# An attention-and-experts block: weight tiles split two steps ahead instead of three, the shift on GpSimd, the router interleaved, the routing's tables in PSUM

## The chip, the cores and the metric

One NeuronCore of one Trainium2 chip runs the whole block. The metric is the device time of one execution in microseconds (us). Engines: TensorE (PE; its weight loads are PEld), VectorE (DVE), ScalarE (ACT), GpSimd (POOL) and SyncE (SP), which issues the transfers.

## The reference, cut to what matters

Two batches of 512 tokens with 256 features go through an attention block that needs no softmax over pairs (running sums instead), and then through 16 routed experts and one shared one.

```python
h = _layernorm(x, axis=-1) * (1 + ca) + sa
x = x + ga * _L0_attn_ref(h, ...)       # exp, cumsum, product with q, cumsum, product with k, the same again with k and v
h = _layernorm(x, axis=-1) * (1 + cb) + sb
scores = jax.nn.softmax(x @ gate_w.T, axis=-1)
topk_w, topk_ids = lax.top_k(scores, TOP_K)                 # 6 of 16
topk_w = topk_w / (topk_w.sum(-1, keepdims=True) + 1e-20)
...                                     # out = sum over experts of c_e * (silu(x @ g.T) * (x @ u.T)) @ w2.T
x = x + gb * _L0_ffn_ref(h, ...)
```

Inside the attention the input is normalised a second time before the projections q, k, v.

## The kernel before, in words

Every product keeps float32 accuracy by three passes: weights and data are each split into a rounded high part and the low rest, and PE adds high·high, low·high and high·low (`three_pass`, L401: `high_passes` at L389 and L390, `low_pass` at L398).

The first part, the head, is an order written out by hand in `HEAD` (L66): groups of products named by batch and kind (z = transposed input, q, qa, k, ka, v, x = transposed result, n = transposed normalised result, router). Batch 0 goes through the whole attention there, batch 1 as far as qa. The second normalisation of a batch (index 1) is a chain over three engines: DVE takes the moments (`moments`, L799), POOL raises the variance to the power -1/2 (`inverse_std`, L282, L285 and L287), DVE multiplies minus the mean by it (`shift`, L844, L848), and ACT normalises with both (`normalize`, L623, L628); for batch 0 DVE takes two of the four tiles itself (L854).

The second part walks 25 weight tiles (3 of the shared expert, 22 of the routed ones) twice, once for each batch: 50 steps. In step s PE makes the products g and u of tile s (`up_g`, `up_u`, L521 and L527), ACT takes silu of g (L704), DVE multiplies u by the routing weight (L1061, not for the shared tiles) and by silu (L1066), ACT rounds the result (`act_high`, L710), DVE takes the rest (`act_low`, L1073), and three steps later (`LAG`) PE does `down` with it. A weight tile comes by a transfer into `stage`; ACT rounds it to `wh` (`weight_high`, L602, L608) and POOL takes `wl`, the rest (`weight_low`, L290, L293). Both are done `LEAD` = 3 steps before PE needs the tile, in the ring of 6 places: tile s + 3 in step s, right behind silu(s) on ACT. A place in the ring is free when `down` of the tile six before it is done (L607), for tile s + 3 the `down` that PE does at the end of step s.

Batch 1's running sums, its products with keys and values, its normalisation, routing and expert weights lie between these steps, by the table `SLOT` (L74) and the dictionary `late` (L1168): ACT and DVE do a piece behind the silu or the activations of a step. `inverse_std(2, 3)` (L371) is POOL's part of batch 1's last normalisation, behind the weight tile of step 18; `normalize_late` (L997, L854) is DVE's.

The router's products (L506) give 16 logits per token; DVE takes softmax and the six largest (`route_shift`, `route_top`), and `route_rest` (L1037) finds what remains without these (`rest`, L1041), subtracts (`comb`, L1043), and scales to sum one (L1045 to L1051). PE turns `comb` (group cT, L511), ACT copies it to `crow` (L680), a transfer writes it to memory, and SP's `cwide` transfers (L252) spread each row over the partitions for L1061. Step 3 is the first that needs one. The first weight tile is written out apart (L555 to L563): g's high passes, the router, g's low pass, then u.

Small tables of the modulation are also DVE's (`gate`, L1109; L1147).

Of the kernel before, what the change touches and what calls it, by code (L numbers as in the profile page):

```python
# [27 lines left out]
ALU = mybir.AluOpType  # L28
ACT = mybir.ActivationFunctionType
AX = mybir.AxisListType  # L30

P = 128
# [22 lines left out]
LEAD = 3  # L55
# [26 lines left out]
def adaln_block(nc, a):  # L82
    ctx = ExitStack()
    with ctx:
# [45 lines left out]
        rest = sb("rest", [P, NT, E + 2])  # L130
# [36 lines left out]
        shift_ready, q_high, mk_full, mod_taken = (sem(n) for n in ("shift_ready", "q_high", "mk_full", "mod_taken"))  # L167
        group_done, group_out = sem("group_done"), sem("group_out")
# [41 lines left out]
        def parts(name):  # L210

            return (name[:-1], int(name[-1])) if name[-1].isdigit() else (name, 0)

# [58 lines left out]
        def _(pool):  # L272
# [9 lines left out]
            def inverse_std(ln, nth, t):  # L282

                pool.wait_ge(var_ready[ln], nth)
                mark(pool.tensor_scalar(var_eps[:, ln, t], mv[:, ln, t, 1], LN_EPS, None, ALU.add))  # L285
                settle()
                pool.tensor_tensor(rstd[:, ln, t], var_eps[:, ln, t], neg_half[:, 0:t.stop - t.start],  # L287
                                   ALU.pow).then_inc(rstd_ready[ln], 1)

# [51 lines left out]
            for name in ("qa", "v", "ka"):  # L341
                proj_low(PROJ[name])
            inverse_std(1, 2, of_batch[1])
# [12 lines left out]
            weight_low(2, 2)  # L356
# [25 lines left out]
        def _(pe):  # L382
# [166 lines left out]
            for g in HEAD[:-1]:  # L549
                group(*g)  # L550
                if g == (0, "k1"):
# [3 lines left out]
            w = [slice(COL_G + k * P, COL_G + (k + 1) * P) for k in range(KD)]  # L555
            first_h, first_l = [wh[:, 0, c] for c in w], [wl[:, 0, c] for c in w]
            pe.wait_ge(wl_ready, 1)
            high_passes(g_ps[0][:], first_h, first_l, [hh[0][:, k, :] for k in range(KD)], True,
                        [(group_out, OUT[0, f"n{k}"]) for k in range(KD)])
            group(*HEAD[-1])  # L560
            low_pass(g_ps[0][:], first_h, [hl[0][:, k, :] for k in range(KD)], True,
                     [(h_split, k + 1) for k in range(KD)]).then_inc(g_done, 1)
            up_u(0, 0, 0)  # L563
# [33 lines left out]
        def _(act):  # L597
# [12 lines left out]
            def proj_high(j, chunks=range(KD)):  # L610
                act.wait_ge(aw_in[j], 16)
                if j in NORMED:
                    act.wait_ge(vec_in, 16)
                    for k in chunks:
# [5 lines left out]
                if KD - 1 in chunks:  # L620
                    ins.then_inc(awh_ready, 1)
# [9 lines left out]
            def out_of(b, name):  # L631
# [3 lines left out]
                if kind in ("z", "n", "q"):  # L635
# [15 lines left out]
                    ins = act.activation(high, src[:], function, **affine)  # L651
                    if kind == "q":
                        ins.then_inc(q_high, 1)
                        if b == 0 and m:
                            act.wait_ge(q_split, KD)
                        if b:
                            act.wait_ge(awl_ready, len(PROJ))
# [68 lines left out]
            proj_high(PROJ["v"], [0])  # L726
            act.wait_ge(biases_ready, 1)
            out_of(0, "q0")
            proj_high(PROJ["v"], [1])
            out_of(0, "q1")  # L730
# [62 lines left out]
        def _(dve):  # L793
# [49 lines left out]

            def shift(b):  # L844

                t = slice(b * NT, (b + 1) * NT)
                dve.wait_ge(rstd_ready[1], b + 1)
                dve.scalar_tensor_tensor(out=neg_mean[:, t], in0=mv[:, 1, t, 0], scalar=-1.0, in1=rstd[:, 1, t],  # L848
                                         op0=ALU.mult, op1=ALU.mult).then_inc(shift_ready, 1)
# [242 lines left out]
            shift(0)  # L1092
# [41 lines left out]
            shift(1)  # L1134
# [106 lines left out]
```

## Time and profile before

| | us |
|---|---|
| median of 3 timed runs (305.51 to 308.58) | 307.27 |
| the profiled execution's own time | 304.54 |
| its span, first to last instruction | 302.7 |
| busy: PE / DVE / ACT / POOL | 274.4 / 203.2 / 145.8 / 131.0 |

A row of the timeline gives start, duration, engine, line, operation, output and inputs, and in brackets how long the engine was idle before it and what released it. A duration contains the time for which an instruction that has been issued waits for a port. A row of the waits sums up, for a line of one engine, its idle time by releaser. PEclk is the TensorE clock that was granted (1.00 is 2.4 GHz, 0.50 is 1.2 GHz).

### The profile page before, as it was taken

The page shows a single profiled execution, that of the slowest core. Times are in us where ns is not written, and L with a number is a line of the kernel's source. Part 1 is how long each engine was busy: PE and PEld are TensorE (multiplying, and loading weights), DVE is VectorE, ACT ScalarE, POOL GpSimd, SP SyncE. Part 2 cuts the span into 40 slices and gives each one's busy share as a digit, 9 for nine tenths or more (in the row PEclk, how much of TensorE's full clock was granted, in tenths as well). Part 3 has the DMA queues.
Part 4 walks back from the last instruction along what each step waited for, and adds up shares of the span by engine and source line. Part 5 has one row for each costly group of instructions (what it writes and reads, how often), then busy time and mean ns, then how long its engine had stood idle before and what let it go on. Part 6 is the DMA issues. An engine that isn't in the chain of part 4 may idle for free.

```text
span 302.7 us, 3758 instructions
## 1 busy us (share of the span) xinstructions
PE 274.4 (91%) x1180; PEld 217.4 (72%) x1180; DVE 203.2 (67%) x345; ACT 145.8 (48%) x231; POOL 131.0 (43%) x96
## 2 busy tenths in 40 slices
PE   3989859489999979998997999999999999999995
PEld 2867638367787747886884888777888888888883
DVE  2995989964989988999557455735544455445552
ACT  4474854434524468653551646553455444554320
POOL 1456686651444454643344233442444334443300
PEclk9979778977999999999997999999999999999999
DMA  7940021100158445355354143255455544554101
GB/s 238 396 184 2 0 53 52 52 0 3 52 148 229 148 129 165 92 174 168 94 174 144 58 147 96 75 164 193 144 168 173 159 148 140 159 173 139 53 3 69
DMA packets 18353, 37.53 MB, mean 124 GB/s; under 512 B 2944, under 2 KB 4736, under 8 KB 18208
## 3 DMA queue, kind: packets, MB, share of 16 engines
q1 hardware_dynamic: 17424, 35.95, 37.8%
q10 hardware_dynamic: 912, 1.38, 1.4%
q8 instruction: 8, 0.13, 0.2%
q14 instruction: 9, 0.07, 0.1%
HBM read 36.20 MB, written 1.11 MB: 123 GB/s over the span
## 4 chain that ended last, share of the span: by engine, by line
PE 59%; DVE 24%; issue 6%; ACT 5%; DMA 3%; POOL 2%; SPq 0%; DVEq 0%; ACTq 0%; POOLq 0%
PE bank L389 19%; PE bank L398 19%; PE bank L390 18%; DVE run L929 3%; DVE qkv L938 2%; DVE run L927 2%; DVE bank L1061 1%; DMA xtok<-in_x 1%; DVE act_l L1073 1%; DVE bank L1066 1%; DMA cwide<-crows 1%; DVE xtok L854 1%; PE bank L506 1%; DVE run L886 1%; DVE comb L1043 1%
## 5 line engine op out<-in xcount | busy, mean ns | idle before, releaser
L293 POOL TENSOR_TENSOR wl<-stage,wh 128x768 fp32r<-128x768 f32 x50 | 94.4, 1888 | 124.5 <-ACT wh L608 124.5
L389 PE MATMUL bank<-hh,wh 128*128 128x512 f32 x200 | 81.1, 406 | 1.2 <-ACT hh L651 0.7
L390 PE MATMUL bank<-hh,wl 128*128 128x512 f32 x200 | 80.1, 401 | 0.0
L608 ACT ACTIVATE wh<-stage 128x768 fp32r<-128x768 f32 x50 | 42.2, 846 | 69.2 <-PE bank L398 69.0
L398 PE MATMUL bank<-hl,wh 128*128 128x512 f32 x200 | 64.1, 403 | 0.0
L1073 DVE TENSOR_TENSOR act_l<-bank,act_h 128x512 fp32r<-128x512 f32 x50 | 34.2, 683 | 38.4 <-ACT act_h L710 38.3
L710 ACT ACTIVATE act_h<-bank 128x512 fp32r<-128x512 f32 x50 | 29.4, 587 | 37.9 <-DVE bank L1066 37.2
L1061 DVE TENSOR_TENSOR bank<-bank,cwide 128x512 f32<-128x512 f32 x44 | 30.6, 696 | 25.0 <-PE bank L398 23.7
L389 PEld LDWEIGHTS bank<-hh,wh 128*128 128x128 f32 x200 | 38.4, 192 | 11.0 <-ACT hf L659 1.0
L398 PEld LDWEIGHTS bank<-hl,wh 128*128 128x128 f32 x200 | 38.2, 191 | 9.2
L390 PEld LDWEIGHTS bank<-hh,wl 128*128 128x128 f32 x200 | 38.3, 192 | 8.7
L1066 DVE TENSOR_TENSOR bank<-sg,bank 128x512 f32<-128x512 f32 x50 | 34.8, 696 | 7.9 <-DVEq L1063 3.3
L389 PE MATMUL bank<-act_h,wh 128*128 128x512 f32 x100 | 39.4, 394 | 0.7 <-DVE xT L1083 0.7
L390 PE MATMUL bank<-act_h,wl 128*128 128x512 f32 x100 | 39.4, 394 | 0.0
L398 PE MATMUL bank<-act_l,wh 128*128 128x512 f32 x100 | 38.9, 389 | 0.0
L704 ACT ACTIVATE sg<-bank 128x512 f32<-128x512 f32 x50 | 29.8, 597 | 6.2 <-PE bank L398 5.1
L389 PEld LDWEIGHTS bank<-act_h,wh 128*128 128x128 f32 x100 | 18.8, 188 | 5.7 <-DVE xT L1083 1.2
L398 PEld LDWEIGHTS bank<-act_l,wh 128*128 128x128 f32 x100 | 18.8, 188 | 4.3
L390 PEld LDWEIGHTS bank<-act_h,wl 128*128 128x128 f32 x100 | 18.8, 188 | 4.3
L886 DVE RECIPROCAL run<-run 128x256 f32<-128x256 f32 x8 | 13.9, 1741 | 0.0
L929 DVE RECIPROCAL run<-run 128x512 f32<-128x512 f32 x4 | 13.4, 3354 | 0.1
L300 POOL TENSOR_TENSOR qkv<-qkv,ew 128x512 f32<-128x512 f32 x8 | 10.2, 1281 | 6.0 <-ACT ew L670 5.9
(136 smaller groups left out, 293.2 us busy)
## 6 DMA issues: line engine op xcount, KB each, us to landing
stage<-in_tiles SPq DMA_DIRECT2D x50, 384.0 KB, 3.3
cwide<-crows SPq DMA_DIRECT2D x40, 128.0 KB, 3.5
cwide<-crows SPq DMA_DIRECT2D x8, 224.0 KB, 3.4
cwide<-crows SPq DMA_DIRECT2D x8, 192.0 KB, 3.4
qkv<-in_aw SPq DMA_DIRECT2D x5, 256.0 KB, 5.5
cwide<-crows SPq DMA_DIRECT2D x8, 160.0 KB, 3.4
xT<-in_xT SPq DMA_DIRECT2D x1, 1024.0 KB, 10.4
outT<-xT ACTq DMA_DIRECT2D x4, 256.0 KB, 2.5
```

What stands on the lines that cost most here:

```text
L293: pool.tensor_tensor(wl[:, r % RING, :], stage[:, r % STAGE, 0:WCOLS], wh[:, r % RING, 0:WCOLS], ALU.subtract).then_inc(wl_ready, 1)
L389: pe.matmul(out, wts_h[k], x_h[k], start=first and k == 0, stop=False)
L390: pe.matmul(out, wts_l[k], x_h[k], start=False, stop=False)
L398: ins = pe.matmul(out, wts_h[k], x_l[k], start=False, stop=last and k == n - 1)
L608: act.activation(wh[:, r % RING, :], stage[:, r % STAGE, :], ACT.Copy).then_inc(wh_ready, 1)
L704: act.activation(sg[:, r % 2, :], g_ps[r % 2][:], ACT.Silu).then_inc(silu_done, 1)
L710: act.activation(act_h[:, r % 3, :], u_ps[r % len(u_ps)][:], ACT.Copy).then_inc(acth_ready, 1)
L886: last[m] = mark(dve.reciprocal(run[:, m, c], run[:, m, c]))
L929: dve.reciprocal(run[:, m, :], run[:, m, :]).then_inc(inverted, 1)
L1061: dve.tensor_tensor(u, u, cwide[:, r % CWIDE, :], ALU.mult).then_inc(weighted, 1)
L1066: dve.tensor_tensor(u, sg[:, r % 2, :], u, ALU.mult).then_inc(act_ready, 1)
L1073: dve.tensor_tensor(act_l[:, r % 3, :], u_ps[r % len(u_ps)][:], act_h[:, r % 3, :], ALU.subtract).then_inc(actl_ready, 1)
```

## The change

`LEAD` becomes 2: ACT and POOL prepare tile s + 2 in step s, only tiles 0 and 1 in the head, and tile 2 in step 0. `shift` is gone: DVE multiplies the mean by -1 right behind the moments, and POOL multiplies by the inverse deviation behind `inverse_std`; for batch 1 this stands ahead of two of POOL's projection splits. On ACT the two halves of the rounding of v's weights move behind q1's high half. The first tile's g and u high passes come together, ahead of the router, whose eight products alternate with the four low passes. `rest` and the difference (`chosen`) lie in PSUM bank 7 instead of SBUF; `comb` is written only at the end.

```diff
-LEAD = 3
+LEAD = 2
...
-        rest = sb("rest", [P, NT, E + 2])
...
+        rest = side_ps[:, 0:NT * (E + 2)].rearrange("p (t e) -> p t e", t=NT)
+        chosen = side_ps[:, D:D + NT * E].rearrange("p (t e) -> p t e", t=NT)
...
                 pool.tensor_tensor(rstd[:, ln, t], var_eps[:, ln, t], neg_half[:, 0:t.stop - t.start],
                                    ALU.pow).then_inc(rstd_ready[ln], 1)
+                if ln == 1:
+                    pool.wait_ge(neg_mean_ready, nth)
+                    pool.wait_ge(rstd_ready[1], nth)
+                    pool.tensor_tensor(neg_mean[:, t], neg_mean[:, t], rstd[:, 1, t], ALU.mult).then_inc(shift_ready, 1)
...
-            for name in ("qa", "v", "ka"):
+            proj_low(PROJ["qa"])
+            inverse_std(1, 2, of_batch[1])
+            for name in ("v", "ka"):
                 proj_low(PROJ[name])
-            inverse_std(1, 2, of_batch[1])
...
-            weight_low(2, 2)
...
             pe.wait_ge(wl_ready, 1)
-            high_passes(g_ps[0][:], first_h, first_l, [hh[0][:, k, :] for k in range(KD)], True,
-                        [(group_out, OUT[0, f"n{k}"]) for k in range(KD)])
-            group(*HEAD[-1])
-            low_pass(g_ps[0][:], first_h, [hl[0][:, k, :] for k in range(KD)], True,
-                     [(h_split, k + 1) for k in range(KD)]).then_inc(g_done, 1)
-            up_u(0, 0, 0)
+            for k, high in enumerate(((group_out, OUT[0, "n0"]), (n_high, 1))):
+                pe.wait_ge(*high)
+                for out, w_h, w_l, _ in first_tile:
+                    high_passes(out, w_h[k:k + 1], w_l[k:k + 1], [hh[0][:, k, :]], k == 0)
...
+            for t in range(NT):
+                for k in range(KD):
+                    ins = pe.matmul(out_router[:, t * E:(t + 1) * E], hf[:, k, t * P:(t + 1) * P], wgate[:, k, :],
+                                    start=k == 0, stop=k == KD - 1)
...
+                out, w_h, _, done = first_tile[t // KD]
+                k = t % KD
+                pe.wait_ge(h_split, k + 1)
+                ins = pe.matmul(out, w_h[k], hl[0][:, k, :], start=False, stop=k == KD - 1)
...
                     if kind == "q":
                         ins.then_inc(q_high, 1)
                         if b == 0 and m:
+                            proj_high(PROJ["v"])
                             act.wait_ge(q_split, KD)
...
+                if ln == 1:
+                    tiles = slice(b * NT, (b + 1) * NT)
+                    dve.wait_ge(var_ready[1], b + 1)
+                    dve.tensor_scalar(neg_mean[:, tiles], mv[:, 1, tiles, 0], -1.0, None,
+                                      ALU.mult).then_inc(neg_mean_ready, 1)
...
-                mark(dve.tensor_tensor(comb[:], p, rest[:, :, 0:E], ALU.subtract))
-                settle()
-                mark(dve.tensor_reduce(small[:, 3, :], comb[:], AX.X, ALU.add))
+                mark(dve.tensor_tensor(chosen, p, rest[:, :, 0:E], ALU.subtract))
+                settle()
+                mark(dve.tensor_reduce(small[:, 3, :], chosen, AX.X, ALU.add))
...
-                dve.tensor_tensor(comb[:], comb[:], wide(small[:, 5, :]), ALU.mult).then_inc(comb_ready, 1)
+                dve.tensor_tensor(comb[:], chosen, wide(small[:, 5, :]), ALU.mult).then_inc(comb_ready, 1)
...
-            shift(0)
+            dve.wait_ge(rstd_ready[1], 1)
...
-            shift(1)
```

How the order changes, first on POOL in the head, before (`awl` is the low part of a projection's weights, `hf` and `sg` hold q, k and v's scaled weights; `wl` is the low part of a weight tile):

```order
L285 TENSOR_SCALAR var_eps<-mv 128x4
L287 TENSOR_TENSOR rstd<-var_eps,neg_half 128x4
L313 TENSOR_TENSOR awl<-qkv1,awh 128x512
L313 TENSOR_TENSOR awl<-sg,awh 128x512
L313 TENSOR_TENSOR awl<-qkv1,awh 128x512
L285 TENSOR_SCALAR var_eps<-mv 128x4
L287 TENSOR_TENSOR rstd<-var_eps,neg_half 128x4
L300 TENSOR_TENSOR qkv0<-qkv0,ew 128x512 x2
```

and now:

```order
L288 TENSOR_SCALAR var_eps<-mv 128x4
L290 TENSOR_TENSOR rstd<-var_eps,neg_half 128x4
L320 TENSOR_TENSOR awl<-qkv1,awh 128x512
L288 TENSOR_SCALAR var_eps<-mv 128x4
L290 TENSOR_TENSOR rstd<-var_eps,neg_half 128x4
L295 TENSOR_TENSOR neg_mean<-neg_mean,rstd 128x4
L320 TENSOR_TENSOR awl<-sg,awh 128x512
L320 TENSOR_TENSOR awl<-qkv1,awh 128x512
```

Batch 1's inverse deviation and its shift stand ahead of the splits of v and ka.

On PE at the first weight tile (bank0 is g, bank2 is u, bank3 the router), before:

```order
L476 MATMUL bank7<-ident,xtok 128x128 x4
L389 MATMUL bank0<-hh0,wh 128x512
L390 MATMUL bank0<-hh0,wl 128x512
L389 MATMUL bank0<-hh0,wh 128x512
L390 MATMUL bank0<-hh0,wl 128x512
L506 MATMUL bank3<-wgate,hf 128x16 x8
L398 MATMUL bank0<-hl0,wh 128x512 x2
```

and now, from the second k on:

```order
L396 MATMUL bank0<-hh0,wh 128x512
L397 MATMUL bank0<-hh0,wl 128x512
L396 MATMUL bank2<-hh0,wh 128x512
L397 MATMUL bank2<-hh0,wl 128x512
L576 MATMUL bank3<-wgate,hf 128x16 x2
L583 MATMUL bank0<-hl0,wh 128x512
L576 MATMUL bank3<-wgate,hf 128x16 x2
L583 MATMUL bank0<-hl0,wh 128x512
L576 MATMUL bank3<-wgate,hf 128x16 x2
L583 MATMUL bank2<-hl0,wh 128x512
L576 MATMUL bank3<-wgate,hf 128x16 x2
L583 MATMUL bank2<-hl0,wh 128x512
```

Three low passes now stand between the first and the last product of the router, and u's high passes ahead of it.

## Rows read from the trace of the kernel before

**Rows 1.** The page, costliest groups: ACT's roundings of weight tiles (busy, mean ns | idle before, releaser).

```profile
L608 ACT ACTIVATE wh<-stage 128x768 fp32r<-128x768 f32 x50 | 42.2, 846 | 69.2 <-PE bank L398 69.0
```

**Rows 2.** The waits of PE from 66 us on: us in total, times, longest.

```profile
PE bank L476 <- DVE xtok L854: 2.1, 2, 1.5
PE bank L398 <- DVE mxl L814: 1.2, 1, 1.2
PE bank L498 <- DVE xT L921: 0.8, 1, 0.8
...
PE bank L389 <- DVE xT L1083: 0.7, 1, 0.7
...
PE bank L511 <- DVE comb L1051: 0.4, 1, 0.4
```

**Rows 3.** The timeline: batch 1's shift in the head.

```profile
28.32 1.23 DVE L848 SCALAR_TENSOR_TENSOR neg_mean<-mv,rstd 128x4 f32<-128x4 f32 x1 [2.89 <-POOL rstd L287]
```

**Rows 4.** The timeline around the second gate's table, at the end of batch 0's keys.

```profile
42.67 0.60 ACT L690 ACTIVATE mxh<-bank 128x512 fp32r<-128x512 f32 x1 [0.71 <-DVE bank L944]
43.26 1.83 POOL L293 TENSOR_TENSOR wl<-stage,wh 128x768 fp32r<-128x768 f32 x1
...
43.91 1.21 DVE L1147 TENSOR_SCALAR modT<-modT 128x4 f32<-128x4 f32 x1
...
45.88 1.22 DVE L927 TENSOR_TENSOR_SCAN run<-ew,bank 128x512 f32<-128x512 f32 x1 [0.23 <-ACT ew L670]
45.98 1.28 POOL L300 TENSOR_TENSOR qkv<-qkv,ew 128x512 f32<-128x512 f32 x1 [0.89 <-ACT ew L670]
```

**Rows 5.** The timeline from the router to the first use of its weights.

```profile
69.15 1.85 PE L506 MATMUL bank<-wgate,hf 128*128 128x16 f32 x16
...
74.78 1.84 POOL L293 TENSOR_TENSOR wl<-stage,wh 128x768 fp32r<-128x768 f32 x1 [6.85 <-ACT wh L608]
...
77.14 0.40 PE L389 MATMUL bank<-hh,wh 128*128 128x512 f32 x1
...
77.38 1.89 DVE L1043 TENSOR_TENSOR comb<-prob,rest 128x64 f32<-128x64 f32 x1
...
81.34 0.60 PE L511 MATMUL bank<-ident,comb 128*16 128x128 f32 x4
...
82.61 0.58 ACT L680 ACTIVATE crow<-bank 16x512 f32<-16x512 f32 x1
...
89.14 0.70 DVE L1061 TENSOR_TENSOR bank<-bank,cwide 128x512 f32<-128x512 f32 x1 [1.23 <-DMA cwide<-crows]
```

**Rows 6.** Windows, PE alone: us, PE busy (matmuls), granted clock, DMA share, GB/s.

```profile
158.00:160.00 2.00, 2.00 (x11) 1.00 0.06 19
...
162.00:164.00 2.00, 0.62 (x2) 0.78 0.27 71
164.00:166.00 2.00, 2.00 (x6) 0.50 0.65 195
```

**Rows 7.** The timeline at PE's step 6, and DVE's product of step 13.

```profile
92.39 0.69 DVE L892 TENSOR_TENSOR run<-run,qkv 128x512 f32<-128x512 f32 x1
...
92.57 2.24 POOL L293 TENSOR_TENSOR wl<-stage,wh 128x768 fp32r<-128x768 f32 x1 [4.97 <-ACT wh L608]
...
92.92 0.40 PE L389 MATMUL bank<-hh,wh 128*128 128x512 f32 x1
...
135.03 1.74 DVE L892 TENSOR_TENSOR run<-run,qkv 128x512 f32<-128x512 f32 x1
```

**Rows 8.** The timeline of batch 1's last normalisation, steps 18 and 19.

```profile
157.19 1.85 POOL L293 TENSOR_TENSOR wl<-stage,wh 128x768 fp32r<-128x768 f32 x1 [2.33 <-ACT wh L608]
...
159.32 1.04 POOL L287 TENSOR_TENSOR rstd<-var_eps,neg_half 128x4 f32<-128x4 f32 x1
...
160.39 2.93 DVE L854 TENSOR_SCALAR xtok<-xtok,mv,rstd 128x256 f32<-128x256 f32 x4 [4.07 <-POOL rstd L287]
...
163.38 0.47 PE L476 MATMUL bank<-ident,xtok 128*128 128x128 f32 x1 [1.55 <-DVE xtok L854]
```

More of the change, by code:

```diff
@@ L167, in adaln_block @@
         shift_ready, q_high, mk_full, mod_taken = (sem(n) for n in ("shift_ready", "q_high", "mk_full", "mod_taken"))
+        neg_mean_ready, n_high = sem("neg_mean_ready"), sem("n_high")
         group_done, group_out = sem("group_done"), sem("group_out")
@@ L553, in _ @@
                     modulation(["sb", "cb", "gb"], wmod_in, bank[0])
-            w = [slice(COL_G + k * P, COL_G + (k + 1) * P) for k in range(KD)]
-            first_h, first_l = [wh[:, 0, c] for c in w], [wl[:, 0, c] for c in w]
+            first_tile = [(out[0][:], [wh[:, 0, col + k * P:col + (k + 1) * P] for k in range(KD)],
+                           [wl[:, 0, col + k * P:col + (k + 1) * P] for k in range(KD)], done)
+                          for out, col, done in ((g_ps, COL_G, g_done), (u_ps, COL_U, u_done))]
             pe.wait_ge(wl_ready, 1)
-            high_passes(g_ps[0][:], first_h, first_l, [hh[0][:, k, :] for k in range(KD)], True,
-                        [(group_out, OUT[0, f"n{k}"]) for k in range(KD)])
-            group(*HEAD[-1])
-            low_pass(g_ps[0][:], first_h, [hl[0][:, k, :] for k in range(KD)], True,
-                     [(h_split, k + 1) for k in range(KD)]).then_inc(g_done, 1)
-            up_u(0, 0, 0)
+            for k, high in enumerate(((group_out, OUT[0, "n0"]), (n_high, 1))):
+                pe.wait_ge(*high)
+                for out, w_h, w_l, _ in first_tile:
+                    high_passes(out, w_h[k:k + 1], w_l[k:k + 1], [hh[0][:, k, :]], k == 0)
+            pe.wait_ge(gate_in, 16)
+            pe.wait_ge(group_out, OUT[0, "n1"])
+            pe.wait_ge(h_split, 1)
+            out_router = group_bank(0, "router")
+            for t in range(NT):
+                for k in range(KD):
+                    ins = pe.matmul(out_router[:, t * E:(t + 1) * E], hf[:, k, t * P:(t + 1) * P], wgate[:, k, :],
+                                    start=k == 0, stop=k == KD - 1)
+                if t == NT - 1:
+                    ins.then_inc(group_done, 1)
+                out, w_h, _, done = first_tile[t // KD]
+                k = t % KD
+                pe.wait_ge(h_split, k + 1)
+                ins = pe.matmul(out, w_h[k], hl[0][:, k, :], start=False, stop=k == KD - 1)
+                if k == KD - 1:
+                    ins.then_inc(done, 1)
             pe.wait_ge(group_out, OUT[0, "router"])
@@ L608, in weight_high, with proj_high @@
                 act.activation(wh[:, r % RING, :], stage[:, r % STAGE, :], ACT.Copy).then_inc(wh_ready, 1)
-            def proj_high(j, chunks=range(KD)):
+            def proj_high(j):
                 act.wait_ge(aw_in[j], 16)
@@ L613, in proj_high @@
                     act.wait_ge(vec_in, 16)
-                    for k in chunks:
+                    for k in range(KD):
                         c = slice(k * D, (k + 1) * D)
@@ L619, in proj_high @@
                     ins = act.activation(awh[:, j].rearrange("p k c -> p (k c)"), aw[:, j, :], ACT.Copy)
-                if KD - 1 in chunks:
-                    ins.then_inc(awh_ready, 1)
+                ins.then_inc(awh_ready, 1)
             def normalize(b, tiles):
@@ L651, in out_of @@
                     ins = act.activation(high, src[:], function, **affine)
+                    if kind == "n" and b == 0 and m:
+                        ins.then_inc(n_high, 1)
                     if kind == "q":
@@ L725, in _ @@
             proj_high(PROJ["qa"])
-            proj_high(PROJ["v"], [0])
             act.wait_ge(biases_ready, 1)
-            out_of(0, "q0")
-            proj_high(PROJ["v"], [1])
-            out_of(0, "q1")
+            for m in range(KD):
+                out_of(0, f"q{m}")
             proj_high(PROJ["ka"])
@@ L842, in ln1 @@
                 moments(1, b)
[L844 to L849, printed above, removed]
             def normalize(ln, b, tiles, done, src=None):
```

## The prediction

> **What bounds the kernel now.** I read the page's engine shares and groups first, then PE's waits, then the timeline at each of them. PE is busy for 274.4 of 302.7 us, so the 50 steps go at PE's pace and only three things can shorten them: its waits, the stretches in which it runs at half clock, and the head before the first step. From 66 us on PE's waits are short: 2.1 us for batch 1's last normalisation, 1.2 for the low part of its keys, 0.8 for its attention output, 0.7 for the last sum of batch 0, 0.4 for `comb` [rows 2]. The head is a chain that goes through DVE, ACT and POOL by turns.
>
> Two things are to be seen beside that. ACT stood idle for 69.0 us ahead of `wh` because a place in the ring was not yet free: it waited for PE's `down` [rows 1]. And some tiny instructions of DVE last as long as the POOL instruction beside them: L1147 on 128x4 elements takes 1.21 us and ends with POOL's `wl` (43.26 + 1.83 = 45.09) [rows 4]; L1043 on 128x64 takes 1.89 us [rows 5]. Such an instruction waits until POOL's is over.
>
> **The change part by part.** The sum is made against the profiled execution (span 302.7, its own time 304.54, so 1.84 around the span). The timed runs have a median of 307.27, 2.7 above it; I set the difference against the median.
>
> *The shift on POOL, and the order of the head.* L848 for batch 1 waited 2.89 us for POOL's power and then took 1.23 us, and DVE's next running sum stood behind it [rows 3]. Now DVE goes on as soon as the exponential is there, and POOL's power comes ahead of two splits. What DVE puts in its place, 128x4 times -1, and POOL's product on 128x4 are an estimate of 0.2 us each (POOL's power on 128x4 takes 1.04 [rows 8]). The running sums should come about 1.3 us earlier, so the rounded keys of L690 at 41.4 instead of 42.67 [rows 4]; bounds 0 (POOL's splits of v block the small instructions of the first gate instead) and 2.0.
>
> This gain I expect to be lost at once. Behind the keys DVE has five tiny instructions, L1147 and the gate, then the running sum L927 at 45.88, which until now waited only for the exponential [rows 4]. All five work in SBUF alone. Until now they ended in the gap of 0.9 us between POOL's `wl` (45.09) and its product L300 (45.98) [rows 4]. `wl` moves less than the exponential does, as it stands behind a split that waits for ACT's rounding of a weight tile: I put it at 42.7 to 44.55, the product at 44.7. The gap shrinks to some 0.15 us, and the rest of the gate waits for the product, 1.28 us: 44.7 + 1.3 + 0.3 = 46.3 for L927. That is +0.4. If the gate still slips in, L927 comes at 44.5 to 45.3, -0.6 to -1.4. I take +0.4, by L1147's own row.
>
> The Trainium skill ("SBUF — State Buffer", section "Who interferes with whom") says that VectorE and GpSimd share a pair of ports as a lock, and that the order of issue decides who blocks. By it alone the gate's first waiting instruction could go first each time and the head keep its 1.3 us. The row of L1147 agrees that a whole POOL instruction is waited for; no row shows who wins when both wait.
>
> *The router interleaved.* Three low passes stand between the router's first and last product; with u's high passes ahead, the logits come later by about 0.8 us (the router starts at about 69.3 instead of 69.15 [rows 5], plus three products at 2.0/11 = 0.18 to 0.23 [rows 6]). PE's own work is the same, and this part would save PE the waits between the passes. But PE can't use that:
>
> *LEAD = 2 at the start.* Tile 2 is now prepared in step 0, behind the router, softmax and silu(0) on ACT, in the place where tile 3 was: POOL at 74.78 [rows 5] + 0.8, so ready at 77.4. PE, which began tile 2 at 77.14 [rows 5], would be there at about 74.9 (router and low passes over at 72.0, then 12 products of tile 1 at up to 0.23), stands still for 2.6 us, and begins at 77.5: +0.4. Whether the clock falls behind this stop is open. After 2 us in which PE was busy for 0.62, it was granted 0.50, and 6 products took the time of 11 [rows 6]; some 3 us of that cost 1.3 us. So PE comes to cT +0.4 to +1.7 late.
>
> *PSUM tables, batch 0.* L1061 takes 0.70 for 512 elements [rows 5], so L1043 with 64 can't need more once nothing blocks it; I put it at 0.25, an estimate, and `comb` is ready 1.6 us earlier. If an operand in PSUM doesn't free it, the 0.65 below and the 0.4 for batch 1 are not won. The earlier `comb` alone gains nothing: cT stood behind step 3's g on PE and ran at 81.34 [rows 5]. But DVE's next product, ACT's rounding behind it and `wh` come earlier, so that `crow` starts when cT ends, at 81.95, instead of 82.61 [rows 5]: -0.65. With PE's lateness, `crow` and the first use of the weights (L1061, 89.14 [rows 5]) move by -0.25 to +1.1. I take +0.5, the middle.
>
> *LEAD = 2 in steps 3 to 8.* DVE runs two steps behind PE here, ACT is tied to it, and so is the preparation: POOL's `wl` from 92.57 to 94.81 now makes the tile that PE wants at 92.92 [rows 7]: 1.9 us of waiting. But PE waits for DVE at the end of this stretch anyway, 1.2 us for the keys' low part [rows 2]; DVE's chain sets the end, and the wait is only taken earlier. I take 0; bounds 0 and +1.9.
>
> *LEAD = 2 from step 9 on.* The place in the ring is free long before, ACT need not wait for `down`, and `wl` starts some 2.3 us earlier in each step. PE never waits for a tile before or after. What it gives is on POOL and DVE:
> - Batch 1's attention output, 0.8 us of waiting [rows 2]: DVE's product at 135.03 took 1.74 us beside `wl` [rows 7], about 1.05 of it blocked, and is free now; another of the same chain may be hit in its place, up to 1.85. I take -0.3; bounds -0.8 and +0.7.
> - Batch 1's normalisation. POOL waited 2.33 us for ACT ahead of `wl` at 157.19, and the power at 159.32 stood behind it; DVE had waited 4.07 us for the power; its four tiles took 2.93 us, the last of them blocked by the next `wl`, and PE's last transpose came at 163.38 [rows 8]. All of this comes 2.2 us earlier. Gone are PE's 2.1 us of waits [rows 2] and the half clock behind them (6 products in 2 us instead of 11 for about 3 us: 1.3 us [rows 6]). I take -3.3; bounds -2.1 (the clock falls all the same) and -3.8 (the fourth tile isn't blocked).
> - Batch 1's `comb`: -0.4; the last sum of batch 0, which stood behind an ACT rounding that no longer waits for `down`: -0.7 [rows 2].
>
> **Sum:** +0.4 + 0.5 + 0 - 0.3 - 3.3 - 0.4 - 0.7 = -3.8 us: span 298.9, own time 300.7, and against the median 307.27 - 3.8 = 303.5.
>
> **The rivals.**
> *A, what is won late is paid early.* PE's stop at tile 2 lets the clock fall (`crow` +1.1), the waits of steps 6 and 7 come on top (+1.9 bound), and the clock falls at the normalisation too (-2.1). 0.4 + 1.1 + 1.9 - 0.3 - 2.1 - 1.1 = -0.1: 307.2, no change. For it: the tiles are really late by the rows; against it: DVE's chain hides the second.
> *B, the gate slips in.* The head keeps its 1.3 us instead of losing 0.4, and the clock holds at tile 2 (-0.25): -3.8 - 1.7 - 0.75 = -6.3: 301.0. By the skill's rule on issue order this is what comes out; the trace doesn't decide it.
> *C, slower.* In steps 3 to 6 DVE's product with two inputs in SBUF begins just ahead of POOL's `wl`: 92.39 against 92.57 [rows 7]. ACT's chain to `wh` starts at the same instruction of DVE as the product's. If ACT gets there 0.2 us sooner, the product is blocked for the whole `wl`, 1.85 us, in each of four steps: +7.4, and all of it on the chain that ends at step 8. -3.8 + 7.4 = +3.6: 310.9. It decides from a lead of 0.2 us on; against it: neither ACT's nor DVE's order within these steps is touched.
>
> **How the numbers follow.** Chances: forecast 0.55, A 0.23, B 0.13, C 0.09. The forecast's own range is 301.8 to 306.3, by the bounds at tile 2 (-0.75, +0.6), at the attention output (-0.5, +1.0) and at the normalisation (-0.5, +1.2). The range that should hold 8 times in 10 reaches to B with its bounds below and past A above: 299.8 to 308.0. A change of 1% (3.1 us, to 304.2 or 310.3) is about what a measurement of this kernel can tell from none: faster by over 1% are B and seven tenths of the forecast, 0.13 + 0.39 = 0.52; within 1% are A and the rest of the forecast, 0.39; slower is C, 0.09.
>
> **What would show it.** Right: POOL's power of step 18 directly behind a `wl` that starts near 155, and PE's transposes without the long wait; ACT's idle time ahead of `wh` far below 69 us; L1043 at a quarter of a microsecond; PE waiting for POOL's `wl` ahead of tile 2 and of tiles 6 and 7, a wait that doesn't occur before. One of the gate's small instructions stretched to a microsecond beside POOL's product. Wrong: PE's waits for `wl` in later steps too, or the keys' low part later than the first use of the weights explains; then `LEAD` costs more than the normalisation gives. Wrong the other way: the keys' running sum ahead of 45 us.

## The result, and the profile after

The changed kernel takes 297.21 us (median of 4 runs) beside 306.59 for the kernel before in the same session: a ratio of 0.965, interval 0.954 to 0.976, some 9.4 us. The ratios here, and the times in the table of the experiments, leave out runs in a slow state, over 1.5% above the fastest of their kernel (here one of 299.75 us). The forecast was 303.5 and the range 299.8 to 308.0. The profiled execution went from 304.54 (span 302.7) to 297.43 (span 295.5), 7.1 us.

What the forecast named is there to be read. The page's groups on ACT (busy, mean ns | idle before, releaser), first one from before, then two of the changed kernel:

```profile
L710 ACT ACTIVATE act_h<-bank 128x512 fp32r<-128x512 f32 x50 | 29.4, 587 | 37.9 <-DVE bank L1066 37.2
```

```profile
L734 ACT ACTIVATE act_h<-bank 128x512 fp32r<-128x512 f32 x50 | 30.0, 599 | 83.1 <-DVE bank L1086 76.5
...
L630 ACT ACTIVATE wh<-stage 128x768 fp32r<-128x768 f32 x50 | 42.1, 842 | 0.0
```

The 69 us that ACT stood idle ahead of `wh` [rows 1] are gone. Most of them now lie ahead of `act_h`, where ACT waits for DVE (83.1 us beside 37.9), and ahead of `sg`, silu's result (20.7 beside 6.2): the idle time of the engine has mostly changed its place. PE's waits from 66 us on (us in total, times, longest), to be held against [rows 2]:

```profile
PE bank L396 <- POOL wl L300: 3.8, 3, 2.3
PE bank L505 <- DVE xT L941: 1.0, 1, 1.0
PE bank L396 <- ACT hh L672: 0.7, 1, 0.7
PE bank L396 <- ACT ew L694: 0.5, 1, 0.5
PE bank L483 <- DVE xtok L874: 0.5, 1, 0.5
```

The waits for `wl` are new; that for batch 1's normalisation is 0.5 instead of 2.1, that for the low part of the keys 0.2 instead of 1.2. `comb` and the last sum of batch 0 no longer appear. Around tile 2 the timeline shows (start, us), as in [rows 5]:

```profile
75.70 3.68 POOL L300 TENSOR_TENSOR wl<-stage,wh 128x768 fp32r<-128x768 f32 x2 [7.62 <-ACT wh L630]
...
77.56 0.50 PE L396 MATMUL bank<-hh,wh 128*128 128x512 f32 x1 [2.32 <-POOL wl L300]
77.60 0.23 DVE L1063 TENSOR_TENSOR bank<-prob,bank 128x64 f32<-128x64 f32 x1
...
78.12 1.29 DVE L1067 TENSOR_SCALAR small<-small 128x4 f32<-128x4 f32 x1
```

PE stands still for 2.32 us (2.6 was forecast) and begins at 77.56 (77.5). The subtraction takes 0.23 us instead of 1.89, but the next instruction with both ends in SBUF, L1067, is held by POOL's `wl` in its place. At the normalisation of batch 1, as in [rows 8]:

```profile
155.41 1.84 POOL L300 TENSOR_TENSOR wl<-stage,wh 128x768 fp32r<-128x768 f32 x1 [1.77 <-ACT wh L630]
...
157.53 1.04 POOL L290 TENSOR_TENSOR rstd<-var_eps,neg_half 128x4 f32<-128x4 f32 x1
...
158.60 2.90 DVE L874 TENSOR_SCALAR xtok<-xtok,mv,rstd 128x256 f32<-128x256 f32 x4 [1.75 <-POOL rstd L290]
...
161.56 0.33 PE L483 MATMUL bank<-ident,xtok 128*128 128x128 f32 x1 [0.46 <-DVE xtok L874]
```

The power comes 1.8 us earlier and the last transpose too; the granted clock now stays at 1.00 where it fell to 0.50 [rows 6].

What nobody looked for shows in the long loop, where neither kernel waits. Windows of PE (us, PE busy with the number of products, granted clock, DMA share, GB/s), first before, then after:

```profile
240.00:280.00 40.00, 40.00 (x173) 1.00 0.50 157
```

```profile
240.00:280.00 40.00, 40.00 (x178) 1.00 0.48 151
```

The same 40 us at the same full clock hold five products more. The timeline of PE gives the reason, before and after:

```profile
252.84 0.40 PE L389 MATMUL bank<-hh,wh 128*128 128x512 f32 x1
...
257.03 0.40 PE L389 MATMUL bank<-hh,wh 128*128 128x512 f32 x1
```

```profile
252.17 0.39 PE L396 MATMUL bank<-hh,wh 128*128 128x512 f32 x1
...
256.25 0.39 PE L396 MATMUL bank<-hh,wh 128*128 128x512 f32 x1
```

From the first product of a step to that of the next, 18 products later, it takes 4.19 us before and 4.08 after: 0.233 and 0.227 us for a product. By the page, the instructions of ACT, DVE and POOL keep their mean durations (`wh` 846 and 842 ns, `act_l` 683 and 684, `wl` 1888 and 1905), so it is not one clock for all that differs.

### The profile page after: what moved, and what is told of

The parts are those of the page before. It is cut to its first block, busy times and chain, and to the rows that moved or that the text cites. A ratio compares the mean times of both kernels' runs of the same rounds, so it can differ in the third digit from the quotient of the medians.

```text
span 295.5 us, 3761 instructions
## 1 busy us (share of the span) xinstructions
PE 271.7 (92%) x1180; PEld 218.8 (74%) x1180; DVE 203.2 (69%) x345; ACT 144.9 (49%) x231; POOL 132.4 (45%) x98
## 3 DMA queue, kind: packets, MB, share of 16 engines
q10 hardware_dynamic: 912, 1.38, 1.4%
## 4 chain that ended last, share of the span: by engine, by line
PE 58%; DVE 18%; issue 7%; POOL 5%; DMA 5%; ACT 3%; SPq 1%; DVEq 0%; ACTq 0%; POOLq 0%
PE bank L396 17%; PE bank L397 17%; PE bank L405 17%; POOL wl L300 3%; DMA cwide<-crows 3%; PE bank L418 2%; DVE run L906 2%; DVE bank L1081 2%; DVE qkv L958 2%; DMA wmod<-in_wmod 2%; PE bank L433 1%; DVE act_l L1093 1%; DVE run L949 1%; DVE qkv L917 1%; DVE xT L1103 1%
## 5 line engine op out<-in xcount | busy, mean ns | idle before, releaser
L300 POOL TENSOR_TENSOR wl<-stage,wh 128x768 fp32r<-128x768 f32 x50 | 95.2, 1905 | 116.6 <-ACT wh L630 116.6
L396 PE MATMUL bank<-hh,wh 128*128 128x512 f32 x200 | 79.9, 400 | 4.4 <-POOL wl L300 3.8
L397 PE MATMUL bank<-hh,wl 128*128 128x512 f32 x200 | 78.5, 392 | 0.0
L734 ACT ACTIVATE act_h<-bank 128x512 fp32r<-128x512 f32 x50 | 30.0, 599 | 83.1 <-DVE bank L1086 76.5
L405 PE MATMUL bank<-hl,wh 128*128 128x512 f32 x196 | 61.0, 393 | 0.0
L1081 DVE TENSOR_TENSOR bank<-bank,cwide 128x512 f32<-128x512 f32 x44 | 30.7, 697 | 36.0 <-PE bank L405 31.4
L405 PEld LDWEIGHTS bank<-hl,wh 128*128 128x128 f32 x196 | 37.1, 189 | 7.9
L728 ACT ACTIVATE sg<-bank 128x512 f32<-128x512 f32 x50 | 29.8, 596 | 20.7 <-PE bank L405 20.7
```

Source lines behind the costliest of these rows:

```text
L300: pool.tensor_tensor(wl[:, r % RING, :], stage[:, r % STAGE, 0:WCOLS], wh[:, r % RING, 0:WCOLS], ALU.subtract).then_inc(wl_ready, 1)
L396: pe.matmul(out, wts_h[k], x_h[k], start=first and k == 0, stop=False)
L397: pe.matmul(out, wts_l[k], x_h[k], start=False, stop=False)
L405: ins = pe.matmul(out, wts_h[k], x_l[k], start=False, stop=last and k == n - 1)
L728: act.activation(sg[:, r % 2, :], g_ps[r % 2][:], ACT.Silu).then_inc(silu_done, 1)
L734: act.activation(act_h[:, r % 3, :], u_ps[r % len(u_ps)][:], ACT.Copy).then_inc(acth_ready, 1)
```

## The experiments

The change does one thing that its diff does not say. The tensors of SBUF stand one behind the other in the order in which they are declared. With `rest` in PSUM, 288 bytes of each partition are gone, and everything behind it stands 288 bytes lower: `wh` at 153280 instead of 153568, and with it `wl`, `act_h` and `act_l`. `hh`, which PE streams against `wh`, is declared earlier and stays at 118464. (These places are worked out from the declared sizes.) The distance from `hh` to `wh` is 34816 bytes after the change, which is 136 times 256, and 35104 before, 32 more than 137 times 256.

The table has all kernels that were run. "Off" is that distance beyond a multiple of 256. "Step" is the start of one step's first product to the next in the loop. "Stretch" runs from the first product of step 0 to the first of the last step, in the profiled execution. "Time" is the median. The times come from several sessions, in which the kernel before had medians of 304.9 to 306.7 us.

| kernel | off | step | stretch | time |
|---|---|---|---|---|
| before | 32 | 4.19 | 223.2 | 306.59 |
| changed | 0 | 4.08 | 216.0 | 296.98 |
| e1: changed, 288 unused bytes | 32 | 4.19 | 218.1 | 299.57 |
| e2: before, 32 unused | 64 | 4.18 | 222.7 | 305.36 |
| e3: before, 64 unused | 96 | 4.18 | 223.0 | 305.60 |
| e4: changed, lead of three | 0 | 4.08 | 218.2 | 301.01 |
| e5: before, `rest` last | 0 | 4.08 | 220.4 | 302.46 |
| e6: changed, 64 unused | 64 | 4.18 | 218.7 | 299.83 |
| e7: changed, 320 unused | 64 | 4.18 | 218.3 | 299.10 |
| e8: changed, 288 unused at the end | 0 | 4.08 | 215.8 | 297.34 |
| e9: changed, `hh` moved as well | 0 | 4.08 | 216.1 | 296.86 |
| e10: changed, weights moved alone | 64 | 4.17 | 218.6 | 299.47 |
| e11: changed, tables in SBUF | 0 | 4.08 | 216.1 | 296.94 |
| e12: changed, tile 2 in the head | 0 | 4.08 | 214.4 | 295.25 |
| e13: e5 with the lead of two alone | 0 | 4.08 | 214.8 | 296.31 |
| e14: changed, 128 unused | 128 | 4.17 | 218.0 | 299.31 |
| e15: changed, shift on DVE | 0 | 4.08 | 214.2 | 296.23 |
| e16: changed, `hh` and `hl` moved alone | 64 | 4.18 | 216.8 | 299.60 |
| e17: changed, 256 unused | 0 | 4.08 | 216.7 | 296.49 |
| e18: e13 with tile 2 in the head | 0 | 4.08 | 215.3 | 295.62 |

**Is it the place? e1 to e4.** One unused tensor each, or the lead put back.

```diff
         prob = sb("prob", [P, NT, E + 2])
+        sb("unused", [P, NT, E + 2])
         top8 = sb("top8", [P, NT, 8])
```

> The changed kernel with one edit: an unused SBUF tensor of 288 bytes in each partition where the table rest stood before, so that all later tensors (wh, wl, act_h, act_l among them) start again 32 bytes past a multiple of 64, as in the kernel before. No instruction changes. Theory 'place' (the pitch of TensorE's 512-column products depends on where the weight tiles and activation tiles start in SBUF): the step of 18 products takes 4.19 us again instead of 4.08, 50 steps lose 5.4 us: some 302 to 303 us against 297.2. Rival 'lead' (the shorter step comes from weight tiles written two steps ahead and from tables in PSUM): 4.08 us and 297 us, as the changed kernel. Rival 'chance' (run or chip): pitch as it comes, no pattern with the address.

In e2 and e3 the kernel before gets `sb("unused", [P, 8])` and `[P, 16]` there.

> The kernel before with one edit: 32 unused bytes in each partition behind the table rest, so that the weight and activation tiles start at a multiple of 64 bytes. No instruction changes. 'Place': the step falls from 4.19 to 4.08 us, 50 steps give 5.4 us: some 301 us against 306.6, more than half of what the whole change gave, without any of its edits. 'Lead' and 'chance': 306.6 us, as before.

> Control: the kernel before with 64 unused bytes in each partition at the same place; all later tensors move, but they still start 32 bytes past a multiple of 64. 'Place', if it is the start within 64 bytes that counts: 4.19 us for a step and 306.6 us, no change. If any move would do, or the absolute address counts: another pitch. 'Lead' and 'chance': 306.6 us.

e4 sets the lead to three and puts the third low tile back:

```diff
-LEAD = 2
+LEAD = 3
...
             weigh(3, 1, 0)
+            weight_low(2, 2)
             for c in HALF:
```

> The changed kernel with a lead of three steps again (the third low weight tile back in GpSimd's head); the shift, the interleaved router and the tables in PSUM stay, and so do the addresses. 'Place': the step stays at 4.08 us. 'Lead': it goes back to 4.19, some 5 us lost. On top, by the terms of the prediction: TensorE's wait of 2.3 us for the low tile of step 2 goes (-1 to -2 us), ScalarE and GpSimd again stand behind the third tile before the normalisation of batch 1 (+2 to +3 us): 'place' 297 to 299 us, 'lead' 301 to 304 us.

The unused bytes of e1 bring 4.19 us back and 2.6 us of time (ratio to before 0.978, 0.970 to 0.986, where the change has 0.954 to 0.976; what sets the two apart is the step, and the builds taken together below). The lead of e4 leaves the step at 4.08: the rival "lead" falls. But e2, at a multiple of 64 bytes, stays slow: the first form of my theory falls as well. e2 and e3 are as fast as before (0.998, 0.995 to 1.001, and 0.998, 0.994 to 1.002). e4's profiled execution, 302.56 us, began step 0 3.0 us later than the changed kernel's (last section), so its 301.01 may hold more than the lead; in the stretch, the lead of three costs 2.2 us. Either ran at half clock once there, the changed kernel behind tile 2 and e4 from 113 us on.

**Which place? e5 to e8.** e5 takes from the change nothing but the addresses:

```diff
-        rest = sb("rest", [P, NT, E + 2])
...
         act_l = sb("act_l", [P, 3, S], F32R)
+        rest = sb("rest", [P, NT, E + 2])
```

> The kernel before with one edit: the SBUF table rest is declared last, so that every other tensor stands at exactly the address that it has in the changed kernel (wh 153280, act_h 194240); no instruction changes. 'Exact place' (what counts is these addresses, and not the multiple of 64, which the padded kernel before has ruled out): 4.08 us for a step, some 301 us against 306. 'Kernel' (the pitch belongs to what the changed kernel does, not to addresses) and 'chance': 4.18 us for a step, 306 us.

The other three put 16 or 80 unused floats where `rest` stood, or 72 behind the last tensor.

> The changed kernel with 64 unused bytes in each partition where rest stood: wh at 153344, a multiple of 128, where it has 64 over a multiple of 128 in the changed kernel. 'Exact place': a multiple of 128 is what the slow padded kernel before had too, so 4.18 us for a step, near 300 us as with the 288 bytes. 'Multiple of 64 with the changed kernel's instructions': 4.08 us and 297 us. 'Chance': either, with no pattern.

> The changed kernel with 320 unused bytes: wh at 153600, exactly where it stood in the padded kernel before that took 4.18 us for a step. 'Exact place': 4.18 us, near 300 us. 'Multiple of 64 with the changed kernel's instructions': 4.08 us and 297 us.

> Control: the changed kernel with 288 unused bytes behind its last tensor; nothing moves, no instruction changes. 'Exact place' and 'kernel': 4.08 us for a step and 297 us, as the changed kernel. 'Chance' (the pitch differs from one loading of a program to the next): 4.18 us can come here as well as 4.08.

All four came out as "exact place" said. Moving one declaration, with no instruction changed, makes the kernel before 1.0% faster (0.990, 0.986 to 0.994). Its window in the loop:

```profile
240.00:280.00 40.00, 40.00 (x179) 1.00 0.51 159
```

**Relative to what? e9, e10, e14, e16, e17.** All are the changed kernel with unused bytes at one or two places:

```diff
+        sb("unused", [P, 16])              # e9, e16
         hh = [sb(f"hh{b}", [P, KD, S], F32R) for b in range(B)]
         hl = [sb(f"hl{b}", [P, KD, S], F32R) for b in range(B)]
+        sb("unused_too", [P, 16])          # e16
...
+        sb("unused", [P, 32])              # e14; 64 in e17
         top8 = sb("top8", [P, NT, 8])
...
+        sb("unused", [P, 16])              # e10
         wh = sb("wh", [P, RING, WCOLS], F32R)
         wl = sb("wl", [P, RING, WCOLS], F32R)
+        sb("unused_too", [P, 16])          # e10
```

> The changed kernel with 64 unused bytes in each partition ahead of hh: the streamed tiles (hh, hl, act_h, act_l) and the weight tiles (wh, wl) all move by 64 and stand at multiples of 128, with the same distances between them as in the changed kernel. 'Absolute place' (weights must start 64 over a multiple of 128): 4.18 us for a step, near 300 us. 'Relative place' (the weights slow TensorE when they stand at another place within 128 bytes than what is streamed, as in the runs that moved the weights and left hh): 4.08 us and 297 us.

> The changed kernel with 64 unused bytes ahead of wh and 64 behind wl: only the weight tiles (and sg, act_h, act_l by a whole 128) move; wh and wl at multiples of 128, hh, hl, act_h and act_l as before at 64 over one. 'Relative place': all 18 products of a step are slow, 4.18 to 4.2 us, near 300 us. 'Absolute place of the weights': the same. If it is the place of the streamed tiles act_h and act_l or of other tensors (stage, sg): 4.08 us.

> The changed kernel with 128 unused bytes where rest stood: the weight tiles stand 128 further from hh (distance 34944 bytes, a multiple of 128 but not of 256). 'The place within 128 bytes counts': 4.08 us for a step and 297 us. 'A larger multiple (256 to 2048)': 4.18 us and near 300 us.

> The changed kernel with 64 unused bytes ahead of hh and 64 behind hl: the streamed tiles hh and hl stand at multiples of 128, the weights and act_h, act_l at 64 over one. 'Each product's own pair of tiles counts': the 12 products of a step that stream hh or hl are slow (some 0.09 us a step), the 6 that stream act_h or act_l are fast: 4.16 to 4.17 us for a step, 299 us. 'The place of the weights alone': 4.08 us.

> The changed kernel with 256 unused bytes where rest stood: the weight tiles stand 256 further from hh than in the changed kernel. 'A multiple of 256 is enough': 4.08 us for a step and 297 us. 'It takes 512 or more' (what the starts of the slices of one tile, 512 bytes apart, have in common in the fast kernels): 4.17 to 4.18 us and 299 to 300 us.

e9 moves streamed and weight tiles together and stays fast: what counts is the distance, not the address. Moving the weights alone (e10) or `hh` and `hl` alone (e16) makes the step slow. Starts in one step of e9, then of e16: the first of the twelve products with `hh` and `hl`, the first of the six with `act_h` and `act_l`, and the first of the next step.

```profile
250.86 0.39 PE L397 MATMUL bank<-hh,wh 128*128 128x512 f32 x1
...
253.58 0.39 PE L397 MATMUL bank<-act_h,wh 128*128 128x512 f32 x1
...
254.94 0.39 PE L397 MATMUL bank<-hh,wh 128*128 128x512 f32 x1
```

```profile
250.95 0.39 PE L398 MATMUL bank<-hh,wh 128*128 128x512 f32 x1
...
253.75 0.39 PE L398 MATMUL bank<-act_h,wh 128*128 128x512 f32 x1
...
255.13 0.39 PE L398 MATMUL bank<-hh,wh 128*128 128x512 f32 x1
```

128 bytes (e14) are slow, 256 (e17) are not. So of all kernels here, those whose distance is a multiple of 256 bytes take 4.08 us for a step, and all others (32, 64, 96 and 128 beyond one) 4.17 to 4.19. Of the changed kernel with all its edits, four builds at such a distance (the changed one, e8, e9, e17) have medians of 296.5 to 297.3 us, and six at others 299.1 to 299.8.

e16 also shows a limit. Its distance from `hh` to `wh` is 64 over a multiple of 256, as in e2, e6 and e7, and its step is theirs, though the addresses are others. The distance from the weights to `act_h` and `act_l` was not touched, and by "own pair" these six products should have stayed fast (4.16 to 4.17 us in all). The twelve take 2.80 us instead of 2.72, which is four fifths of the loss, but the six take 1.38 instead of 1.36. Why these lose as well, and what happens in the memory, no run shows.

**The parts of the change: e11, e13, e15.** e11 is the change without its tables in PSUM:

```diff
-                mark(dve.tensor_tensor(chosen, p, rest[:, :, 0:E], ALU.subtract))
+                mark(dve.tensor_tensor(comb[:], p, rest[:, :, 0:E], ALU.subtract))
```

and the same in the two lines behind it, with `rest` the last tensor of SBUF.

> The sibling: the changed kernel with the routing's tables in SBUF again, rest declared last so that no other address changes. By the prediction the tables are worth 1.0 us or less: the subtraction of each batch is blocked again by GpSimd's low weight tile (1.9 us instead of 0.2 in the first batch), 0.4 to 1 us behind the changed kernel; but since the next small operation on SBUF was blocked in the changed kernel for 1.29 us in its place, 0 to 0.5 us: 297 to 298 us. Rival (the tables in PSUM slow a neighbour): faster than the changed kernel.

Its subtraction at tile 2 takes 1.86 us again:

```profile
79.56 1.86 DVE L1062 TENSOR_TENSOR comb<-prob,rest 128x64 f32<-128x64 f32 x1
```

and `comb` is 0.5 us later than in the changed kernel, counted from step 0's first product. The stretch is the same, 216.1 and 216.0: PE has not come to `cT` when either `comb` is done.

e13 has the lead alone, on e5:

```diff
-LEAD = 3
+LEAD = 2
...
-            weight_low(2, 2)
```

> The kernel before with rest declared last (the fast place, 302.5 us) and the lead of two steps alone: no third low weight tile in GpSimd's head; shift, router and tables as before. 'The lead does it' (by the prediction the normalisation of batch 1 comes 3.3 us earlier, comb and the last sum 1.1 us, and tile 2 waits): 298 to 299 us, and the stretch from the last product before n0 to the first behind it takes 5.1 us instead of 7.5. 'Shift or router do it': 301 to 302.5 us.

296.31 us, 0.967 of before (0.960 to 0.975): as much as the whole change. From e5 to e13 the stretch loses 5.6 us. Router, shift and tables give nothing to be measured on top. With a lead of three it is less clear: e4, which has them, is 2.2 us shorter than e5 in the stretch. Of that, 1.4 us arise in step 20, where e5 ran at half clock and e4 did not, and 0.5 at batch 1's `comb`.

e15 takes the shift back to DVE, with its wait and its product as in the kernel before:

```diff
-            dve.wait_ge(rstd_ready[1], 1)
+            shift(0)
...
+            shift(1)
```

> The changed kernel with the shift back on VectorE at both places, as before; all else stays, addresses too. By the prediction the shift costs or gives nothing but 0.3 us in the head: 297 us, within 0.5 us. If the shift's place carries a part of the gain: 298 us or more; if it costs (the first gate stood 1.3 us behind GpSimd in the changed kernel): 296 us.

Its four runs lie between 296.09 and 300.58: no difference from the changed kernel can be told. Its stretch is 1.8 us shorter for another reason, which the windows of PE at tile 2 show, first the changed kernel's, then e15's:

```profile
76.00:78.00 2.00, 0.44 (x2) 1.00 0.00 0
78.00:80.00 2.00, 2.00 (x8) 0.71 0.66 192
80.00:82.00 2.00, 2.00 (x6) 0.50 0.60 201
```

```profile
76.00:78.00 2.00, 0.00 (x0) 1.00 0.00 0
78.00:80.00 2.00, 1.84 (x8) 1.00 0.40 97
80.00:82.00 2.00, 2.00 (x11) 1.00 0.74 226
```

The same stop of 2.3 us is followed by half clock in one execution and not in the other. Of the twelve kernels with this stop, the profiled executions of three (e1, e15, e16) kept the full clock and those of nine did not; it is worth some 1.5 us. What decides it no run shows.

**A version without the stop: e12 and e18.**

```diff
             for m in range(KD):
                 split_q(1, m)
+            weight_low(LEAD, LEAD)
...
-                weight_low(s + LEAD, s + LEAD)
+                if s:
+                    weight_low(s + LEAD, s + LEAD)
...
+                if g == (1, "qa0"):
+                    weight_high(LEAD, LEAD)
...
-                weight_high(s + LEAD, s + LEAD)
+                if s:
+                    weight_high(s + LEAD, s + LEAD)
```

> The changed kernel with the third weight tile made before the first product of the feed-forward part: ScalarE's high tile before it takes the first exponential of batch 1 (it idles there for 8 us), GpSimd's low tile behind its last split of batch 1 (idle from 58.3 to 61.2 us); step 0 makes none, all later steps make tile s+2 as now. TensorE's wait of 2.32 us at tile 2 goes, and with it the half clock of 79 to 82 us (some 1.5 us more). 'TensorE sets the time there': cT at 80 to 81 us instead of 83.4, and 1.2 to 3 us off the end: 294 to 296 us. Rival ('DVE's attention chain of batch 1 sets the time up to its normalisation'): the first three steps come earlier and TensorE waits later, 297 us.

> The kernel before with rest last and the lead of two steps (296.3 us), and the third weight tile made before the first product of the feed-forward part, as in the run that did so in the changed kernel. No shift, no interleaved router, no tables in PSUM. If the wait at tile 2 still costs there: 294 to 295.5 us. Rival ('without the interleaved router the high tile of step 2 comes in time anyway, TensorE waits for a low tile only at the later step of 1.9 us'): 296 us, no gain.

e12 is the fastest kernel of the case by its median: 295.25 us, 0.963 of before (0.956 to 0.969). `cT` ran at 80.82, beside 83.39 in the changed kernel. PE's longest wait for `wl` is 1.4 us, now at tile 3:

```profile
PE bank L398 <- POOL wl L300: 3.0, 3, 1.4
```

The intervals of e12 and the changed kernel overlap. The stretch is shorter, 214.4 beside 216.0, but so is that of e15, 214.2, which had the stop and kept the full clock: what e12 shows to gain is the half clock behind the stop, not the stop. On e13 the same edit gave nothing to be seen (e18: 0.973, 0.966 to 0.981; its stretch is 0.5 us longer). e13 has no wait at tile 2 to lose; its one wait for a low tile comes later:

```profile
95.11 0.50 PE L388 MATMUL bank<-hh,wh 128*128 128x512 f32 x1 [1.89 <-POOL wl L293]
```

## Why the prediction was wrong in size

The sign and the largest term were right; -3.8 us was forecast, and 7.1 came in the profiled execution, 9.4 in the medians. The step that failed stands in the first sentences: "the 50 steps go at PE's pace and only three things can shorten them". The pace was taken as given. It fell by 0.11 us a step with the distance from `hh` to `wh`, and no term of the sum could hold that. In the stretch the forecast's terms add up to -4.2 us (all but the head's +0.4). With the edits and a slow distance the stretch became 5.1 us shorter (e1, full clock behind tile 2) and 4.5 (e6, half clock there); in the changed kernel, 7.2. So in the profiled executions the place is most of the miss. It is not all of it in the times: the six kernels with all edits at a slow distance have medians of 299.1 to 299.8, at the lower end of the range or just under it. And of the 9.4 us by which the medians differ, the profiled executions show 7.1; where the rest lies is open.

- *PE's pace (not forecast).* 50 steps at 0.11 would be 5 us, but the stretch of e5 is only 2.8 us shorter than that of before. Up to step 18 only 0.3 us of it is left, counted from step 0's first product. Some 0.7 us of the loss fall to step 9, where e5 ran at half clock (0.54 from 110 to 112 us) and before did not; for the rest, PE waits for DVE's chain of batch 1 there, and a faster PE waits longer (argued from the waits, not tried). From step 21 on, 2.4 us arrive in 28 steps. With the change's edits it is 2.7 us (e6 to the changed kernel, both with the half clock at tile 2).
- *Normalisation, -3.3.* Right. With the old addresses (e1 beside before, each counted from step 0's first product) the steps around it came 3.6 us earlier.
- *`comb` of batch 1, -0.4, and the last sum of batch 0, -0.7.* Right in size: -0.5 and -0.8 in e1. The tables have no part in it: e11, with the tables in SBUF, keeps both.
- *Tile 2, +0.5, steps 3 to 8, 0, and attention output, -0.3.* PE's stop came as forecast, and PE's waits in steps 6 and 7 (1.4 us in two) are real and lead nowhere. The half clock behind the stop was left open by the forecast, and the first product that needs the weights (L1081, 90.32) came 1.05 us later than before, counted from step 0, the upper end of what was given. Up to step 18, e1 is 0.2 us earlier than before, without half clock, and e6 0.5 later, with it: the bounds held. At the attention output e1 gains 0.2; in the changed kernel PE waits 1.0 there instead of 0.8.
- *Tables in PSUM.* L1043's time was right (0.23 us for 0.25), its worth was not: the lock went to L1067, and `comb` is not what `cT` waits for (e11).
- *The head, +0.4.* Wrong in its cause. The keys came at 41.53 (41.4), but the gate did slip in before POOL's product, since the exponential came only 0.9 us earlier where the keys came 1.1, and the product behind it at 45.12 instead of 44.7:

```profile
42.68 1.82 POOL L300 TENSOR_TENSOR wl<-stage,wh 128x768 fp32r<-128x768 f32 x1
42.77 1.76 DVE L1166 TENSOR_SCALAR modT<-modT 128x4 f32<-128x4 f32 x1
...
44.90 0.16 DVE L1137 SCALAR_TENSOR_TENSOR modT<-gate_sign,gate_size 128x4 f32<-128x4 f32 x1
45.12 1.29 POOL L307 TENSOR_TENSOR qkv<-qkv,ew 128x512 f32<-128x512 f32 x1 [0.62 <-ACT ew L694]
45.22 1.22 DVE L947 TENSOR_TENSOR_SCAN run<-ew,bank 128x512 f32<-128x512 f32 x1 [0.15 <-DVE modT L1137]
```

L947 is 0.66 us earlier than L927 was [rows 4]. PE lost that again. Its window there, first before, then after:

```profile
64.00:66.00 2.00, 2.00 (x12) 0.97 0.00 0
```

```profile
64.00:66.00 2.00, 2.00 (x9) 0.70 0.00 0
```

Step 0 begins at 67.46 instead of 67.33. So rival B's event took place, and gave none of B's price. That its 301.0 lies nearer to the result than the forecast is chance.

- *The Trainium skill's rule* ("SBUF — State Buffer", "Who interferes with whom"), that the order of issue decides who blocks: at the places read here one engine had always begun before the other was ready, so it was not put to the test. That a whole POOL instruction is waited for, L1166 (1.76 us beside `wl`) and L1067 agree.
- *A* occurred in part: half clock behind the stop and the waits in steps 6 and 7, but the clock held at the normalisation.
- *C* did not occur: DVE's product (L912) began at 93.58, 0.17 us ahead of `wl` as before, and took 0.69.

## What to carry to other kernels

Take the pace of the bounding engine from the trace, and ask of every edit that adds or removes a buffer which tensors it moves; a pad of the same size, with no instruction changed, is the experiment that separates the place from the edit. Here the distance between the two SBUF operands of a product was worth 2.6 us (e1 beside the changed kernel) to 3.1 us (e5, 0.990 of before) of some 306. Compare stretches between two events of the same engine rather than whole spans, when the head varies between executions.

## What was unexpected of the hardware

Two findings stand above: 4.08 us for 18 products at a distance of a multiple of 256 bytes and 4.17 to 4.19 at others, and half clock after a stop of 2.3 us in some executions only. A third is in the head. The 24 products with one column that make the biases took 2.73 to 3.08 us in 16 of the 20 profiled executions and 5.12 in four (e4, e10, e11, e18); step 0 then began at 69.4 to 70.9 us instead of 66.7 to 68.8. The changed kernel and e11 beside it:

```profile
13.88 2.80 PE L449 MATMUL bank<-vec,qkv 128*128 128x1 f32 x24
```

```profile
13.31 5.12 PE L448 MATMUL bank<-vec,qkv 128*128 128x1 f32 x24
```

PEclk reads 1.00 there in both, but the weight loads of these products tell another tale (their durations in ns, shortest, median and longest), in the same order:

```profile
L449 PEld LDWEIGHTS bank<-vec,qkv x24: 192/192/337, 13.5 to 16.4; 128*128 128x128 f32 x24
```

```profile
L448 PEld LDWEIGHTS bank<-vec,qkv x24: 333/333/337, 12.9 to 18.0; 128*128 128x128 f32 x24
```

0.33 us is what a load takes in the changed kernel from 80 to 82 us, where PEclk is 0.50. In every profiled execution the first loads are so slow, whatever PEclk says; the first load of 0.19 comes at 8.4 to 14.7 us in the 16 executions and at 22.8 to 23.9 in the four. In e11:

```profile
22.44 0.32 PEld L395 LDWEIGHTS bank<-h2h,awh 128*128 128x128 f32 x1
22.80 0.19 PEld L396 LDWEIGHTS bank<-h2h,awl 128*128 128x128 f32 x1
```

So PE went at the pace of the lower level (1.2 GHz) from its start, and in the four it left it 8 us or more later. In all four the profiled execution is the slowest run of its kernel, so this may be behind the spread of single runs (293.6 to 299.8 us for the changed kernel). What decides when the pace rises was not tried.
